# Flamingo block on eight cores: keys' norm chain ahead of q's, projection steps behind the maxima, combine weights sooner, broadcasts two at a time

## The chip, the cores and the metric

One Trainium2 chip, one program on all 8 cores, two of the 16 batches on each. The metric is the device time of the slowest core in microseconds. Each core has TensorE (PE), VectorE (DVE), ScalarE (ACT), GpSimd (POOL) and SyncE (SP), each with an instruction queue of its own; they wait for each other by semaphores.

## What is computed

```python
x = x + tanh(g_xattn) * xattn(layernorm(x), ctx)    # x: (16, 128, 128), ctx: (16, 77, 128)
x = x + tanh(g_ffn)   * ffn(layernorm(x))

def xattn(x, ctx):                                   # 16 heads of 8
    q = rmsnorm((x @ Wq).heads) * q_gamma
    k, v = (ctx @ Wkv).heads;  k = rmsnorm(k) * k_gamma
    return softmax(q @ k.T / sqrt(8)) @ v @ Wproj    # 77 keys

def ffn(x):                                          # 8 experts, 128 -> 512 -> 128, the top 2 count
    probs = softmax(x @ Wg + bg); top_v, top_i = top_k(probs, 2); top_v /= top_v.sum() + 1e-6
    combine = sum of top_v * one_hot(top_i)          # (tokens, 8)
    for e in range(8):
        h = silu(x @ W1[e] + b1[e]) * (x @ W3[e] + b3[e])
        out += combine[:, e] * (h @ W2[e] + b2[e])
```

## The kernel before, in words

Each core holds 256 tokens (two batches `b` of 128), mostly with features on the partitions and tokens in the free dimension. Everything is written out by hand, engine by engine; what an engine does next is the order in its own block.

*Transfers (SP).* `a_sb` (keys' and values' weights, context, q's weights; then x) comes in two transfers, `b_sb` in a third, the output projection `wp_sb` in four. Then 24 loads of expert weights (256 KB each), three ahead. When the combine weights are known, SP writes them (`c_rows`, 8 x 256) to memory and loads one row for each expert back, spread over all partitions (`cbc`, 128 KB each), each load issued when the one ahead of it has landed (L253).

*Front.* k, q and x are centred and projected; the norm of each head is formed as exp(-0.5 ln(mean square + eps)) with one refinement: ScalarE squares (`ksq`, `qsq`), TensorE sums by head (`msk_ps`, `msq_ps`), ScalarE takes logarithm and exponential (`kln`, `ky`, `qln`, `qy`), GpSimd squares that (`kt`, `qt`), VectorE does the rest (`kg`, `ku`, `kn`; `scale_q`, `refine_q`, `finish_q` giving `qS`) and `kbd`, keys laid out in blocks. TensorE runs filler products (`hold`) in between. Then the maxima (`largest(b, r)` on TensorE and VectorE), copies of q by block row (`spread`, ScalarE, L360), the scores, from which the maxima are taken off (`max_rows`, `less_max`), exponentials (`prob`), sums, output projection (`wpg`, `wpc`: the projection times the gate and with its mean taken off; four steps on VectorE, L480 to L484), layernorm, and the turned x2.

*Router (VectorE).* 13 linked steps in `router`, each waiting for the one before: six ahead of `hidden(0)`, then three in each `hidden(t)`. The last gives `cw`, which TensorE turns (L924) ahead of `up_gate(5)`, ScalarE copies to `cT` behind `high(3)` (L432), and SP writes out.

*Experts.* Two units of 128 hidden features are a pair `t`; an expert has two pairs, 16 in all. Products in the experts from 1 on are made of three f32r products (high and low halves, L693 to L695). For pair t: TensorE `up_gate(t)`, three pairs ahead of `down(t)`; ScalarE `silu(t)`; VectorE `hidden(t)`; ScalarE `high(t)` (L422), then the low half on VectorE (`low`, L641) for odd t and on GpSimd (L307) for even t; TensorE `down(t)`. `up_gate(t)` waits for `silu(t-2)` (for t = 5 on). `weigh(e)` multiplies an expert's output by its combine weights, `add(e)` adds it; they are done behind `hidden(t)` for t in `ADDED = (6, 7, 9, 11, 13, 15)`. The outputs of experts e and e+2 share a bank, so `down` of expert e's first pair waits until `weigh(e-2)` has read:

```python
if t % EP == 0 and e >= 2:
    pe.wait_ge(y_read, e - 1)
```

Of the kernel before, what the change touches and what calls it, by code (L numbers as in the profile page):

```python
# [8 lines left out]
NB = BATCHES // CORES  # L9
# [26 lines left out]
A_COLS = dict(wkv=2 * D, ctxT=NB * KP, wq=D, xT=T)  # L36
# [15 lines left out]
XT_AT, WP_AT = A_AT["xT"].start, B_AT["wp"].start  # L52
# [9 lines left out]
HOLD = dict(start=(2 * P,) * 3, norm=(4 * P, 4 * P, 2 * P))  # L62
# [23 lines left out]
def build(nc, in_a, in_b, in_g, in_w, c_rows, out):  # L86
# [3 lines left out]
    with ExitStack() as stack:  # L90
# [3 lines left out]
        def sem(name):  # L94
# [46 lines left out]
        e12, cw = sb("e12", [P, NB, 2, EXPERTS]), sb("cw", [P, NB, EXPERTS])  # L141
# [21 lines left out]
        cT_ps, acc_ps = bank[6][0:EXPERTS, T:2 * T], bank[3][:, 0:T]  # L163
# [9 lines left out]
        a_in, xT_in, b_in, wp_in, g_in, out_done = (  # L173
            sem(n) for n in ("a_in", "xT_in", "b_in", "wp_in", "g_in", "out_done"))
# [34 lines left out]
        ROUTED = 13  # L209
# [15 lines left out]
        def on_vector(t):  # L225
            return EP <= t < PAIRS - 1 and t % 2 == 1
# [33 lines left out]
        def _(pool):  # L260
# [52 lines left out]
        def _(act):  # L313
# [18 lines left out]
            for b in range(NB):  # L332
                act.wait_ge(q_full, b + 1)
                nc.scalar.activation(qsq[:, b, :], q_ps[b], ACT.Square).then_inc(qsq_done, 1)

# [3 lines left out]
            act.wait_ge(msq_full, 1)  # L339
            nc.scalar.activation(qln[:, 0, :], msq_ps[0], ACT.Ln, bias=bias_q[:, 0:1]).then_inc(qln_done, 1)  # L340
            act.wait_ge(kln_done, 1)
            nc.scalar.activation(ky[:, :], kln[:, :], ACT.Exp, scale=-0.5).then_inc(ky_done, 1)
            act.wait_ge(qln_done, 1)
            nc.scalar.activation(qy[:, 0, :], qln[:, 0, :], ACT.Exp, scale=-0.5).then_inc(qy_done, 1)
            act.wait_ge(msq_full, 2)
            nc.scalar.activation(qln[:, 1, :], msq_ps[1], ACT.Ln, bias=bias_q[:, 0:1]).then_inc(qln_done, 1)
            act.wait_ge(qln_done, 2)
            nc.scalar.activation(qy[:, 1, :], qln[:, 1, :], ACT.Exp, scale=-0.5).then_inc(qy_done, 1)
# [89 lines left out]
        def _(dve):  # L438
# [39 lines left out]
            dve.wait_ge(tanh_done, 1)  # L478
            dve.wait_ge(wp_in, 16 * BLK)
            ve.tensor_scalar(wpg[:, :], wp, gates[:, 0:1], None, ALU.mult).then_inc(wpg_done, 1)  # L480
            dve.wait_ge(wpg_done, 1)
            link(ve.tensor_reduce(wsum[:, :], wpg[:, :], AX.X, ALU.add))
            link(ve.tensor_scalar(wmean[:, :], wsum[:, :], 1.0 / D, None, ALU.mult))
            ve.tensor_scalar(wpc[:, :], wpg[:, :], wmean[:, 0:1], None, ALU.subtract).then_inc(wpc_done, 1)  # L484

# [19 lines left out]
            scale_q(0)  # L505
# [3 lines left out]
            refine_q(0)  # L509
# [485 lines left out]
```

## Time and profile before

| | us |
|---|---|
| median of 3 runs | 74.31 (73.94 to 74.40) |
| the profiled execution | 73.97 |
| its span on the slowest core (core 3) | 72.4 |
| spans of cores 0 to 7 | 69.7, 67.9, 70.2, 72.4, 69.1, 70.7, 69.0, 70.3 |
| busy on core 3: TensorE, VectorE, ScalarE, GpSimd | 61.5, 42.2, 45.2, 40.2 |
| chain that ended last: TensorE, DMA | 45%, 41% |

The profiled time is 1.57 us longer than the span of its slowest core. In the timelines a row of a few equal instructions has its first start and the time to the last end; neighbours overlap by about 0.1 us, as an engine starts the next while one drains.

### The profile page before, as it was taken

Reading aid. Unit: us, or ns where it says so; the run is one execution under the profiler, and the core shown is the slowest. Engines: PE = TensorE matmul, PEld = TensorE weight load, DVE = VectorE, ACT = ScalarE, POOL = GpSimd, SP = SyncE. Lnnn points to the kernel's source line nnn. Section 1 sums busy time; section 2 is a strip of 40 time slices with the busy share of each in tenths; the row PEclk is TensorE's granted clock in tenths of the full one; section 3 lists DMA queues with packets and bytes.
Section 4 is the critical chain, followed back from the end, with each engine's and each line's share of the span. In section 5 each row is a group of like instructions: output and inputs, shape, how many; then the busy total and the mean of one; then the engine's idle time right before and its main releaser. Section 6 shows DMA issues by size and latency. Waiting matters only on the chain.

```text
span 72.4 us, 1987 instructions; the slowest of 8 cores (67.9 to 72.4 us)
## 1 busy us (share of the span) xinstructions
PE 61.5 (85%) x551; PEld 52.7 (73%) x551; DVE 42.2 (58%) x129; ACT 45.2 (62%) x107; POOL 40.2 (56%) x46
## 2 busy tenths in 40 slices
PE   0799999999999889999999990599899999994600
PEld 0689954346798659999987990599799999993400
DVE  3914587863455534787747480803979778868040
ACT  1564868875570584899999988058498755670000
POOL 4800063600670389949879999992099994215000
PEclk9999999999999999999999999999999999999999
DMA  0734987887889776867910013061304022130302
GB/s 0 191 102 95 285 171 214 160 271 157 258 156 288 215 187 148 294 195 213 196 46 9 1 36 41 4 58 11 72 9 77 11 62 44 28 69 13 68 9 72
DMA packets 5499, 8.21 MB, mean 113 GB/s; under 512 B 744, under 2 KB 2288, under 8 KB 5488
## 3 DMA queue, kind: packets, MB, share of 16 engines
q1 hardware_dynamic: 5344, 8.07, 45.5%
q8 instruction: 5, 0.08, 0.5%
q14 instruction: 6, 0.05, 0.3%
q10 hardware_dynamic: 144, 0.00, 0.1%
HBM read 7.93 MB, written 0.14 MB: 112 GB/s over the span
## 4 chain that ended last, share of the span: by engine, by line
PE 45%; DMA 41%; DVE 4%; issue 4%; ACT 2%; SPq 0%; DVEq 0%; ACTq 0%
DMA wide<-c_rows 39%; PE bank L698 37%; PE bank L694 2%; PE bank L693 2%; PE bank L695 2%; DMA c_rows<-cT 2%; DVE rden L540 1%; ACT hh L422 1%; PE bank L743 1%; DVE filler L451 1%; DVE early L656 1%; PE bank L786 1%; ACT wide L411 1%; DVE x L557 0%; DVE oT L543 0%
## 5 line engine op out<-in xcount | busy, mean ns | idle before, releaser
L268 POOL TENSOR_TENSOR w_lo<-w_raw,w_hi 128x512 fp32r<-128x512 f32 (+1 forms) x21 | 25.9, 1259 | 6.2 <-DVE w_hi L547 4.4
L411 ACT ACTIVATE wide<-bank,b_sb 128x256 f32<-128x256 f32 x32 | 13.5, 479 | 6.7 <-PE bank L695 6.7
L693 PE MATMUL bank<-x2h,w_hi 128*128 128x256 f32 x56 | 16.2, 289 | 0.2 <-DVE hl L641 0.2
L694 PE MATMUL bank<-x2h,w_lo 128*128 128x256 f32 x56 | 15.6, 279 | 0.0
L695 PE MATMUL bank<-x2l,w_hi 128*128 128x256 f32 x56 | 15.6, 279 | 0.0
L307 POOL TENSOR_TENSOR hl<-wide,hh 128x512 fp32r<-128x512 f32 (+1 forms) x8 | 9.2, 1151 | 8.0 <-ACT hh L422 7.9
L326 ACT CAST w_hi<-w_raw 128x512 fp32r<-128x512 f32 (+1 forms) x19 | 11.5, 615 | 0.0
L693 PEld LDWEIGHTS bank<-x2h,w_hi 128*128 128x128 f32 x56 | 10.5, 188 | 0.8 <-issue 0.7
L631 DVE SCALAR_TENSOR_TENSOR wide<-bank,b_sb,wide 128x256 f32<-128x256 f32 x20 | 8.7, 478 | 3.6 <-PE bank L695 2.3
L694 PEld LDWEIGHTS bank<-x2h,w_lo 128*128 128x128 f32 x56 | 10.5, 188 | 0.0
L695 PEld LDWEIGHTS bank<-x2l,w_hi 128*128 128x128 f32 x56 | 10.5, 187 | 0.0
L693 PE MATMUL bank<-hh,w_hi 128*128 128x256 f32 x26 | 7.5, 289 | 3.4 <-DVE early L664 2.4
L693 PEld LDWEIGHTS bank<-hh,w_hi 128*128 128x128 f32 x26 | 4.9, 188 | 3.9 <-issue 3.9
L694 PE MATMUL bank<-hh,w_lo 128*128 128x256 f32 x26 | 7.3, 281 | 0.0
L695 PE MATMUL bank<-hl,w_hi 128*128 128x256 f32 x26 | 7.3, 281 | 0.0
L698 PE MATMUL bank<-filler 128*128 128x256 f32 (+1 forms) x12 | 5.2, 588 | 2.2 <-DVE bias_k L456 2.2
L631 DVE SCALAR_TENSOR_TENSOR bank<-bank,b_sb,wide 128x256 f32<-128x256 f32 x12 | 5.3, 487 | 1.3 <-ACT wide L411 0.7
L664 DVE TENSOR_TENSOR early<-bank,wide 128x256 f32<-128x256 f32 x7 | 3.0, 421 | 5.2 <-DMA wide<-c_rows 5.2
L364 ACT ACTIVATE wide<-bank 77x512 f32<-77x512 f32 x8 | 4.3, 591 | 2.4 <-PE bank L698 2.4
L698 PEld LDWEIGHTS bank<-filler 128*128 128x128 f32 x12 | 2.9, 259 | 3.5 <-issue 3.1
L422 ACT CAST hh<-wide 128x512 fp32r<-128x512 f32 (+1 forms) x8 | 4.4, 576 | 0.9 <-DVE wide L631 0.9
L695 PEld LDWEIGHTS bank<-hl,w_hi 128*128 128x128 f32 x26 | 4.9, 189 | 0.0
(148 smaller groups left out, 113.6 us busy)
## 6 DMA issues: line engine op xcount, KB each, us to landing
w_raw<-in_w SPq DMA_DIRECT2D x24, 256.0 KB, 3.8
wide<-c_rows SPq DMA_DIRECT2D x8, 128.0 KB, 3.2
a_sb<-in_a SPq DMA_DIRECT2D x1, 270.0 KB, 2.8
a_sb<-in_a SPq DMA_DIRECT2D x1, 128.0 KB, 2.9
out_T<-early SPq DMA_DIRECT2D x1, 128.0 KB, 1.7
b_sb<-in_b SPq DMA_DIRECT2D x1, 116.0 KB, 4.0
wp_sb<-in_b SPq DMA_DIRECT2D x4, 16.0 KB
gates<-in_g ACTq DMA_DIRECT2D x1, 1.0 KB, 3.0
```

The costliest lines, as they stand in the source:

```text
L268: nc.gpsimd.tensor_tensor(w_lo[:, slot(e), s], w_raw[:, e, s], w_hi[:, slot(e), s].bitcast(f32), ALU.subtract).then_inc(lo_done[e], 1)
L307: nc.gpsimd.tensor_tensor(hl[:, t % HB, s], hf[:, t % FFB, s], hh[:, t % HB, s].bitcast(f32), ALU.subtract).then_inc(hl_done, units)
L326: nc.scalar.copy(w_hi[:, slot(e), s], w_raw[:, e, s]).then_inc(hi_done[e], 1)
L364: nc.scalar.activation(probs[:, b, r, :], score[b][r][0:KEYS, :], ACT.Exp).then_inc(probs_done, 1)
L411: nc.scalar.activation(hf[:, t % FFB, k * T:(k + 1) * T], up[t][:, k * T:(k + 1) * T], ACT.Silu, bias=b1[:, 2 * t + k:2 * t + k + 1]).then ...
L422: nc.scalar.copy(hh[:, t % HB, s], gate[t][:, s] if on_vector(t) else hf[:, t % FFB, s]).then_inc(hh_done, units)
L631: ve.scalar_tensor_tensor(out=gate[t][:, s] if on_vector(t) else hf[:, t % FFB, s], in0=gate[t][:, s], scalar=b3[:, 2 * t + k:2 * t + k + ...
L664: ve.tensor_tensor(yt[:, e % 2, :], y_ps[e], cbc[:, e, :], ALU.mult).then_inc(y_read, 1)
L693: nc.tensor.matmul(dst, a_hi, b_hi, start=start, stop=False)
L694: nc.tensor.matmul(dst, a_lo, b_hi, start=False, stop=False)
L695: return nc.tensor.matmul(dst, a_hi, b_lo, start=False, stop=stop)
L698: return nc.tensor.matmul(dst, a, b, start=start, stop=stop, **more)
```

## The change

1. `a_sb`: the order is now context, q's weights, keys' and values' weights, x; the first transfer ends ahead of the values' half, which comes as a fourth transfer, behind `b_sb` (semaphore `v_in`).
2. Front: TensorE makes k's head sum between q(0)'s and q(1)'s projection; ScalarE does k's logarithm, then q(0)'s square, k's exponential, q(1)'s square, then logarithm and exponential of q(0) and of q(1); VectorE finishes keys ahead of q(0); GpSimd makes the second half of `kbd` ahead of q(1)'s square; one filler product of 512 columns less.
3. VectorE: the projection's first two steps go between the third and the last maximum of batch 1, the other two behind it.
4. Router: the comparison and the two products for the combine weights become one step of four small instructions; 11 steps instead of 13.
5. TensorE turns the combine weights ahead of `down(1)` (in bank 7 instead of 6), and `down(2)` waits for their copy; ScalarE copies them in step t = 2 behind its cast instead of in step 4.
6. SP: a broadcast waits for the load before the last, so two are in flight.
7. Pair 14's low half is made on VectorE, and in the last step its high and low half come ahead of `silu(15)` and `hidden(15)`.

```diff
-A_COLS = dict(wkv=2 * D, ctxT=NB * KP, wq=D, xT=T)
+A_COLS = dict(ctxT=NB * KP, wq=D, wkv=2 * D, xT=T)
-HOLD = dict(start=(2 * P,) * 3, norm=(4 * P, 4 * P, 2 * P))
+HOLD = dict(start=(2 * P,) * 3, norm=(4 * P, 2 * P))
-        cT_ps, acc_ps = bank[6][0:EXPERTS, T:2 * T], bank[3][:, 0:T]
+        cT_ps, acc_ps = bank[7][0:EXPERTS, T:2 * T], bank[3][:, 0:T]
-        ROUTED = 13
+        ROUTED = 11
         def on_vector(t):
-            return EP <= t < PAIRS - 1 and t % 2 == 1
+            return EP <= t < PAIRS - 1 and (t % 2 == 1 or t == PAIRS - 2)
# SP
-            sp.dma_start(a_sb[:, 0:XT_AT], in_a[:, 0:XT_AT]).then_inc(a_in, 16)
+            sp.dma_start(a_sb[:, 0:V_AT], in_a[:, 0:V_AT]).then_inc(a_in, 16)
             sp.dma_start(a_sb[:, XT_AT:A_W], in_a[:, XT_AT:A_W]).then_inc(xT_in, 16)
             sp.dma_start(b_sb[:, :], in_b[:, 0:WP_AT]).then_inc(b_in, 16)
+            sp.dma_start(a_sb[:, V_AT:XT_AT], in_a[:, V_AT:XT_AT]).then_inc(v_in, 16)
...
-                if e:
-                    sp.wait_ge(c_in[e - 1], 16)
+                if e >= 2:
+                    sp.wait_ge(c_in[e - 2], 16)
# GpSimd
-            for b in range(NB):
-                pool.wait_ge(qy_done, b + 1)
-                nc.gpsimd.tensor_tensor(qt[:, b, :], qy[:, b, :], qy[:, b, :], ALU.mult).then_inc(qt_done, 1)
-            pool.wait_ge(kbd_done, 1)
+            square_root_q(0)
+            pool.wait_ge(kn_done, 1)
+            pool.wait_ge(row_done, 1)
             nc.gpsimd.tensor_tensor(kbd[:, 1, :, :], kn[:, KEYS:NK].unsqueeze(1).to_broadcast([P, BLK, KEYS]),
...
+            square_root_q(1)
# ScalarE (root_q: logarithm, then exponential)
             nc.scalar.activation(kln[:, :], msk_ps, ACT.Ln, bias=bias_k[:, 0:1]).then_inc(kln_done, 1)
...
+            square_q(0)
             act.wait_ge(kln_done, 1)
             nc.scalar.activation(ky[:, :], kln[:, :], ACT.Exp, scale=-0.5).then_inc(ky_done, 1)
...
+            square_q(1)
+            for b in range(NB):
+                root_q(b)
...
             for t in range(PAIRS):
+                if t == PAIRS - 1:
+                    high(t - 1)
                 silu(t)
-                if t > EP:
+                if EP < t < PAIRS - 1:
                     high(t - 1)
-                if t == 4:
-                    act.wait_ge(cT_full, 1)
-                    nc.scalar.copy(cT[:, :], cT_ps).then_inc(cT_done, 1)
                 for _ in range(EARLY_CASTS if t < EP else 1):
                     if late:
                         split_hi(*late.pop(0))
+                if t == 2:
+                    act.wait_ge(cT_full, 1)
+                    nc.scalar.copy(cT[:, :], cT_ps).then_inc(cT_done, 1)
# VectorE: kg, ku, kn, scale_q(0), kbd, refine_q(0), finish_q(0), scale_q(1), refine_q(1), finish_q(1)
+            for r in range(ROWG - 1):
+                largest(1, r)
             dve.wait_ge(tanh_done, 1)
             dve.wait_ge(wp_in, 16 * BLK)
             ve.tensor_scalar(wpg[:, :], wp, gates[:, 0:1], None, ALU.mult).then_inc(wpg_done, 1)
             dve.wait_ge(wpg_done, 1)
             link(ve.tensor_reduce(wsum[:, :], wpg[:, :], AX.X, ALU.add))
+            largest(1, ROWG - 1)
             link(ve.tensor_scalar(wmean[:, :], wsum[:, :], 1.0 / D, None, ALU.mult))
...
-                lambda: ve.tensor_tensor(e12[:, :, :, :], iota.unsqueeze(1).unsqueeze(1).to_broadcast(pairs),
-                                         topf.unsqueeze(3).to_broadcast(pairs), ALU.is_equal),
-                lambda: ve.tensor_tensor(cw1, e12[:, :, 0, :], wide(topv[:, :, 0], EXPERTS), ALU.mult),
-                lambda: ve.tensor_tensor(cw2[:, :, :], e12[:, :, 1, :], wide(topv[:, :, 1], EXPERTS), ALU.mult),
+                lambda: each_pick(lambda b, k: ve.scalar_tensor_tensor(
+                    out=(cw1, cw2)[k][:, b, :], in0=iota, scalar=topf[:, b, k:k + 1],
+                    in1=topv[:, b, k:k + 1].to_broadcast([P, EXPERTS]), op0=ALU.is_equal, op1=ALU.mult)),
...
             for t in range(PAIRS):
+                if t == PAIRS - 1:
+                    low(t - 1)
                 hidden(t)
-                if on_vector(t - 1):
+                if on_vector(t - 1) and t < PAIRS - 1:
                     low(t - 1)
# TensorE
-            for b in range(NB):
-                mm(q_ps[b], wc[:, :], xT[:, cols(b)]).then_inc(q_full, 1)
+            mm(q_ps[0], wc[:, :], xT[:, cols(0)]).then_inc(q_full, 1)
             pe.wait_ge(head_done, 1)
             pe.wait_ge(ksq_done, 1)
             mm(msk_ps, head_w[:, :], ksq[:, :]).then_inc(msk_full, 1)
+            mm(q_ps[1], wc[:, :], xT[:, cols(1)]).then_inc(q_full, 1)
...
+            pe.wait_ge(v_in, 16)
...
             for t in range(PAIRS):
-                if t == 2:
+                if t + LAG < PAIRS:
+                    up_gate(t + LAG)
+                if t == 1:
                     pe.wait_ge(route_step, ROUTED)
                     pe.wait_ge(silu_done, 6)
                     for b in range(NB):
                         ins = nc.tensor.transpose(cT_ps[:, cols(b)], cw[:, b, :], ident)
                     ins.then_inc(cT_full, 1)
-                if t + LAG < PAIRS:
-                    up_gate(t + LAG)
+                if t == 2:
+                    pe.wait_ge(cT_done, 1)
                 down(t)
                 if t == 2:
-                    pe.wait_ge(cT_done, 1)
                     mm(acc_ps, b2, cT[:, :], start=False, skip_group_check=True).then_inc(base_full, 1)
```

## Rows read from the trace of the kernel before

**Rows 1.** The chain that ended last, in order of time: start us, us, what
```profile
17.81 4.99 PE bank L698 x132
...
38.81 1.39 DMA c_rows<-cT
...
40.26 5.00 DMA wide<-c_rows
...
66.25 3.04 DMA wide<-c_rows
```

**Rows 2.** Timeline of TensorE, core 3: start us, us, engine, line, operation, [idle before <-releaser]
```profile
35.87 1.03 PE L698 MATMUL bank<-wide,w_raw 128*128 128x256 f32 x4
...
36.74 0.38 PE L924 MATMUL bank<-ident_sb,cw 128*8 128x128 f32 x2
...
46.03 0.36 PE L693 MATMUL bank<-hh,w_hi 128*128 128x256 f32 x1 [2.45 <-DVE early L664]
...
66.31 0.36 PE L693 MATMUL bank<-hh,w_hi 128*128 128x256 f32 x1 [0.93 <-POOL hl L307]
...
67.09 1.03 PE L698 MATMUL bank<-wide,w_raw 128*128 128x256 f32 x4
```

**Rows 3.** Timeline of TensorE, core 1
```profile
43.27 0.36 PE L693 MATMUL bank<-hh,w_hi 128*128 128x256 f32 x1 [0.25 <-DVE early L664]
...
63.65 1.03 PE L698 MATMUL bank<-wide,w_raw 128*128 128x256 f32 x4
```

**Rows 4.** Stretch of one broadcast: us, busy time by engine, clock, DMA share, GB/s
```profile
53.20:56.30 3.10, 3.10 (x29) 3.10 (x28) 2.82 (x7) 2.80 (x8) 3.08 (x3) 1.00 0.25 45
```

**Rows 5.** Timeline of ScalarE, core 3
```profile
8.17 0.39 ACT L338 ACTIVATE kln<-bank,bias_k 128x154 f32<-128x154 f32 x1
...
9.11 0.30 ACT L344 ACTIVATE qy<-early 128x128 f32<-128x128 f32 x1
...
11.07 1.28 ACT L360 ACTIVATE q_blk<-qS,of_row 128x128 f32<-128x128 f32 x4 [0.69 <-DVE qS L499]
...
13.96 0.26 ACT L368 CAST mS<-bank 64x128 fp32r<-64x128 f32 x1
...
34.84 0.65 ACT L326 CAST w_hi<-w_raw 128x512 fp32r<-128x512 f32 x1
...
35.35 0.88 ACT L411 ACTIVATE wide<-bank,b_sb 128x256 f32<-128x256 f32 x2
...
36.07 0.75 ACT L422 CAST hh<-wide 128x256 fp32r<-128x256 f32 x2
...
38.39 0.36 ACT L432 COPY cT<-bank 8x256 f32<-8x256 f32 x1
...
39.17 0.82 ACT L411 ACTIVATE wide<-bank,b_sb 128x256 f32<-128x256 f32 x2
...
40.93 0.83 ACT L411 ACTIVATE wide<-bank,b_sb 128x256 f32<-128x256 f32 x2
```

**Rows 6.** Timeline of VectorE, core 3
```profile
10.69 0.28 DVE L499 SCALAR_TENSOR_TENSOR qS<-bank,qg 128x128 f32<-128x128 f32 x1
...
10.89 0.47 DVE L516 TENSOR_TENSOR kbd<-kn,of_row 128x308 f32<-128x308 f32 x1
...
16.82 0.48 DVE L526 TENSOR_REDUCE m_t<-bank 128x4 f32<-128x308 f32 x1 [0.89 <-PE bank L698]
...
17.92 0.29 DVE L534 CAST mS<-bank 128x128 fp32r<-128x128 f32 x1 [0.62 <-PE bank L820]
...
64.13 0.88 DVE L631 SCALAR_TENSOR_TENSOR wide<-bank,b_sb,wide 128x256 f32<-128x256 f32 x2 [0.65 <-PE bank L695]
...
64.92 0.41 DVE L664 TENSOR_TENSOR early<-bank,wide 128x256 f32<-128x256 f32 x1
```

**Rows 7.** Timeline of GpSimd, core 3, near the end
```profile
64.89 1.27 POOL L307 TENSOR_TENSOR hl<-wide,hh 128x512 fp32r<-128x512 f32 x1 [2.97 <-ACT hh L422]
```

**Rows 8.** Instructions on the first transfer's tile, to 8 us: ns min/median/max, first and last start
```profile
L698 PE MATMUL bank<-a_sb,wc x4: 421/421/421, 6.7 to 7.3; 128*128 128x128 f32 x4
```

More of the change, by code:

```diff
@@ L51 @@
 B_AT, B_W = places(B_COLS)
-XT_AT, WP_AT = A_AT["xT"].start, B_AT["wp"].start
+XT_AT, V_AT, WP_AT = A_AT["xT"].start, A_AT["wkv"].start + D, B_AT["wp"].start
 SPLIT = EXPERTS - 2
@@ L140, in build @@
         top, topi = sb("top", [P, NB, 8]), sb("topi", [P, NB, 8], u32)
-        e12, cw = sb("e12", [P, NB, 2, EXPERTS]), sb("cw", [P, NB, EXPERTS])
+        cw = sb("cw", [P, NB, EXPERTS])
         cT = sb("cT", [EXPERTS, T])
@@ L170, in build @@
         y_ps = [bank[6 + e % 2][:, 0:T] for e in range(EXPERTS)]
-        a_in, xT_in, b_in, wp_in, g_in, out_done = (
-            sem(n) for n in ("a_in", "xT_in", "b_in", "wp_in", "g_in", "out_done"))
+        a_in, xT_in, v_in, b_in, wp_in, g_in, out_done = (
+            sem(n) for n in ("a_in", "xT_in", "v_in", "b_in", "wp_in", "g_in", "out_done"))
         w_in = [[sem(f"w_in{e}_{k}") for k in range(NCH)] for e in range(EXPERTS)]
@@ L331, in _, with square_q, root_q @@
             nc.scalar.activation(xsq[:, :, :].rearrange("p b t -> p (b t)"), xc_ps, ACT.Square).then_inc(xsq_done, 1)
-            for b in range(NB):
+            def square_q(b):
                 act.wait_ge(q_full, b + 1)
                 nc.scalar.activation(qsq[:, b, :], q_ps[b], ACT.Square).then_inc(qsq_done, 1)
+            def root_q(b):
+                act.wait_ge(msq_full, b + 1)
+                nc.scalar.activation(qln[:, b, :], msq_ps[b], ACT.Ln, bias=bias_q[:, 0:1]).then_inc(qln_done, 1)
+                act.wait_ge(qln_done, b + 1)
+                nc.scalar.activation(qy[:, b, :], qln[:, b, :], ACT.Exp, scale=-0.5).then_inc(qy_done, 1)
             act.wait_ge(init, 3)
@@ L338, in _ @@
             nc.scalar.activation(kln[:, :], msk_ps, ACT.Ln, bias=bias_k[:, 0:1]).then_inc(kln_done, 1)
-            act.wait_ge(msq_full, 1)
-            nc.scalar.activation(qln[:, 0, :], msq_ps[0], ACT.Ln, bias=bias_q[:, 0:1]).then_inc(qln_done, 1)
+            square_q(0)
             act.wait_ge(kln_done, 1)
             nc.scalar.activation(ky[:, :], kln[:, :], ACT.Exp, scale=-0.5).then_inc(ky_done, 1)
[L343 to L348, printed above, removed]
+            square_q(1)
+            for b in range(NB):
+                root_q(b)
             act.wait_ge(pool_init, 1)
@@ L513, in _ @@
                                     op0=ALU.add, op1=ALU.mult).then_inc(kn_done, 1)
-            finish_q(0)
+            scale_q(0)
             dve.wait_ge(kn_done, 1)
@@ L517, in _ @@
                              of_row[:, :].unsqueeze(2).to_broadcast([P, BLK, KEYS]), ALU.mult).then_inc(kbd_done, 1)
+            refine_q(0)
+            finish_q(0)
             scale_q(1)
@@ L528, in largest @@
                                  AX.X, ALU.max, negate=True).then_inc(max_done[b], 1)
-            for b in range(NB):
-                for r in range(ROWG):
-                    largest(b, r)
+            for r in range(ROWG):
+                largest(0, r)
+            for r in range(ROWG - 1):
+                largest(1, r)
+            dve.wait_ge(tanh_done, 1)
+            dve.wait_ge(wp_in, 16 * BLK)
+            ve.tensor_scalar(wpg[:, :], wp, gates[:, 0:1], None, ALU.mult).then_inc(wpg_done, 1)
+            dve.wait_ge(wpg_done, 1)
+            link(ve.tensor_reduce(wsum[:, :], wpg[:, :], AX.X, ALU.add))
+            largest(1, ROWG - 1)
+            link(ve.tensor_scalar(wmean[:, :], wsum[:, :], 1.0 / D, None, ALU.mult))
+            ve.tensor_scalar(wpc[:, :], wpg[:, :], wmean[:, 0:1], None, ALU.subtract).then_inc(wpc_done, 1)
             dve.wait_ge(mT_full, 3)
@@ L590, in each_batch, with each_pick @@
                 return ins
+            def each_pick(op):
+                hold()
+                for b in range(NB):
+                    for k in range(2):
+                        ins = op(b, k)
+                return ins
             def after_exp():
@@ L594, in after_exp @@
                 return ve.tensor_reduce(s4[:, :], ex, AX.X, ALU.add)
-            pairs = [P, NB, 2, EXPERTS]
             router = [
@@ L720, in _ @@
             pe.wait_ge(wc_done, 1)
-            for b in range(NB):
-                mm(q_ps[b], wc[:, :], xT[:, cols(b)]).then_inc(q_full, 1)
+            mm(q_ps[0], wc[:, :], xT[:, cols(0)]).then_inc(q_full, 1)
             pe.wait_ge(head_done, 1)
```

10 lines of the change are left out of this document (1 added, 9 removed).

## The prediction

> **What bounds the kernel now.** I read the chain of waits in order of time first, then each engine's timeline around the places where it leaves TensorE, then the same places on the cores that end early. All numbers are of core 3, the slowest, unless another is named.
>
> The reader is to see three things. First, the last third of the chain is no arithmetic: the copy of the turned combine weights ends at 38.75, the write to memory takes 1.39, and then eight broadcast loads follow, each issued only when the one ahead has landed: the first 5.00, the last landing at 69.29 [rows 1]. DMA holds 41% of the chain. TensorE has ended its last product at 68.12 by then [rows 2], so the loads hold the end by about 1.1 us.
>
> Second, the same loads stop TensorE once before: it sits idle 2.45 us until 46.03 [rows 2], because expert 2's down product reuses the bank that `weigh(0)` must have read, and `weigh(0)` needs the first broadcast. On core 1 that first load came sooner: the idle time there is 0.25, and TensorE runs from 43.27 to 64.68, 21.41 us, against 22.09 us on core 3 for the same work (46.03 to 68.12) [rows 2, 3]. Core 1's span ends 3.22 us behind its TensorE (67.9 less 64.68), core 3's 4.28 (72.4 less 68.12). So core 1 shows the kernel without its load chain.
>
> Third, ahead of 36 us no load waits anywhere on the chain; it goes through the norms, ScalarE's copies of q and TensorE's attention products.
>
> **Two loads at a time.** During one broadcast the DMA engines are busy 0.25 of the time [rows 4]: most of its 3.1 us is latency. Two in flight thus should give nearly two per 3.1 us. The chain of eight becomes four pairs, about 5.0 + 3 x 3.3 = 15 us, and ends near 53 instead of 69.3; weights 2 to 7 are then all early. The spare 1.06 at the end (4.28 less 3.22) goes: **-1.06**. The 0.68 that core 3 loses between 46.03 and 68.12 against core 1 goes too (second and third weigh were late): **-0.68**. The Trainium skill's page "DMA: Bandwidth & Descriptors", section "Rules for kernel authors", speaks against it: two transfers side by side serialize, since both spread over the same 16 engines. By that rule at its strictest the eight loads would take as long as now, which is the second rival; the share of 0.25 says that what serializes is a quarter.
>
> **Combine weights sooner.** The router falls from 13 linked steps to 11, both after the tenth in `hidden(1)`, so the weights are there by about 34.6 to 35.2 (four small instructions of at most 0.28 in a row). TensorE reaches the transposes behind `up_gate(4)`, at about 35.9 (where the down products now start [rows 2]) instead of 36.74. Two of them take 0.38 [rows 2], so the copy on ScalarE can start at 36.4 and end at 36.76 (0.36 [rows 5]), against 38.75: 2.0 us sooner. The write goes at 36.8, the first broadcast at 38.3.
>
> This isn't free. The copy now stands in ScalarE's queue behind one cast that ends at 35.49 [rows 5] and must wait until 36.4 for TensorE. Behind it are queued `silu(3)`, which started at 35.35 and now starts at 36.66, 1.3 later, `high(2)` and all the rest. `silu(3)` holds `up_gate(5)` (now 37.55, 0.7 late), and ScalarE has no idle time to catch up: its step without a copy is 1.76 (39.17 to 40.93), with the 36.66 start and steps of 1.85, 1.76 and 1.76, `silu(6)` starts at 42.0, `high(5)` 0.72 behind it (as 36.07 against 35.35) and ends at 43.4 [rows 5]; VectorE's `low(5)` to 44.1; `weigh(0)` 0.42 to 44.5; TensorE goes on 0.25 after it, at 44.75. The first broadcast has 5.8 us (38.3 to 44.1) to land, more than the 5.00 of now, so it is hidden; if it took 7 the stall would be whole. TensorE resumes at 44.75 instead of 46.03: **-1.28**. Ends: 0 if the paired first loads take 7 us, -2.05 if ScalarE's wait costs nothing (TensorE then gets there at 43.98).
>
> TensorE's new wait on the copy ahead of `down(2)` (behind it: that product, the bias product and all experts) is met at 36.8, before 38.4. The bias product was waiting for the copy at 39.1 and no longer does.
>
> **The tail.** For pair 14 the low half moves from GpSimd (1.27 [rows 7]) to VectorE (about 0.68), and both casts go ahead of pair 15's work. TensorE waited 0.93 for it [rows 2]. What is late next is `weigh(5)`, which frees the bank for `down(14)`: it ran at 64.92 to 65.33 behind `hidden(15)` at 64.13 [rows 6], and both slip 0.1 for the new step ahead of them. TensorE can start 0.25 behind it, at 65.66 instead of 66.31: **-0.65** (ends 0 and -0.93). VectorE's own sums end at 67.1, still ahead of TensorE's end (67.4).
>
> **The front.** Keys' chain moves ahead: k's head product loses q(1)'s product ahead of it (passes 0.21 apart there [rows 8]: 0.4 sooner), so ky comes about 0.5 sooner. But q pays: its squares now stand behind k's logarithm and around ky. Step by step: k's logarithm 7.78 (8.17 less 0.4), `square_q(0)` 8.08 to 8.36, TensorE's sum to 8.84, `root_q(0)` 8.93, its exponential at 9.39, which was 9.11 [rows 5]: 0.28 later. GpSimd is free for it at once where it was busy with keys, so the square is only 0.08 later (10.27); then VectorE has kbd (0.47) in front of q's refinement and `finish_q(0)` ends at 11.16 instead of 10.97 [rows 6]. Keys' kbd, last at 11.36 before, is ready at 10.57. So the first maxima products start about 0.27 sooner, at 11.35 instead of 11.62, even though one filler product less stands there.
>
> Who needs which? From 11.07 on ScalarE runs without a break: four copies of q(0), a cast, four copies of q(1), then the maxima's rows at 13.96 [rows 5], and TensorE's `less_max` and all exponentials hang on that. That run starts with q(0), not with the maxima. So the front follows `finish_q(0)`: **+0.20**, with ends of -0.27 (if the maxima decide) and +0.35 (if q's whole 0.28 comes through).
>
> Costed at nothing: the first two projection steps (0.78 together) lie between the third and the last maxima of batch 1, where VectorE is idle 0.89; the other two (0.54) before the copy at 17.92, idle 0.62 [rows 6]. If that cover goes, 0.1 to 0.3 is paid. GpSimd's second q square behind kbd is 0.7 later, but VectorE asks for it only at 11.4. The first transfer without values lands sooner, but TensorE is busy with filler until 4.8 anyway; its product of values waits for a fourth transfer, issued near 2.4, until 6.5 at most, and is reached at 9.1. Everything behind on the SP queue is one issue later; weights run three ahead and nobody waits for them.
>
> **Sum.** -1.06 - 0.68 - 1.28 - 0.65 + 0.20 = -3.47. Against the profiled execution (73.97, span 72.4): span 68.9, time 70.5. The median of before, 74.31, lies 0.34 above that execution; the loads' luck by core makes that spread, and with them off the chain I keep 70.5.
>
> **Rivals.**
> - *ScalarE's wait and q's delay cost nothing*, because the slack of later steps takes them up: -2.05 and -0.27 in the sum, time 69.3 (69.3 to 69.9). For it: TensorE stands still there anyway. Against: `up_gate(5)` asks for `silu(3)` in the same step.
> - *Two in flight are no faster than one.* Then eight loads still take 29.0 us (40.26 to 69.29) and only start 2.0 sooner: they end at 67.3, 3.1 to the end, span 70.4, time 72.0. For it: the first loads, 5.00 here, are slow for a reason that no row shows. Against: the share of 0.25.
> - *Slower: TensorE's clock.* Passes at 6.7 to 7.3 took 0.421 [rows 8], those of the same width at 36.74 two in 0.38 [rows 2], so the start runs at the lower of the two levels (1.2 GHz) although 1.00 is shown as granted. The new order leaves TensorE idle some 0.4 at 8.1 and 0.5 before 11.35. If it fell back there, the unbroken product run of 4.99 from 17.81 [rows 1] would double: +5.0, time 75.5. It decides only if it lasts for over 3.5 us of products. Against: after 2.45 us of idle at 43.6 the products go on at 0.12 apart. The skill's page "TensorE: Matmul & The Clock Gate", section "Part 1: The HAM clock gate (the "warmup" mystery)", says that idleness halves the clock; that this 2.45 did not is what the trace shows.
> - *No effect:* the first pair lands past 46 and the tail meets another late step: 73.3 to 74.3.
>
> **Chances.** Forecast 0.60 (70.0 to 71.2); costs vanish 0.17; loads serialize 0.14; no effect 0.05; clock 0.04. The 80% range takes in the rival on each side: 69.3 to 72.1. This kernel can't tell changes under 1% (73.6 to 75.1). Faster 0.91, same 0.05, slower 0.04.
>
> **What would show it.** Two broadcasts in flight and the last landed before 56; the copy of the combine weights near 36.8, with ScalarE idle 0.9 ahead of it; `silu(3)` near 36.7; TensorE's idle time ahead of expert 2's down product 0.5 to 1.0 instead of 2.45; no wait for GpSimd before `down(14)` but a short one for `weigh(5)`; copies of q(0) at 11.2 to 11.3, maxima at 12.2; span ending 3.2 behind the last product. I am wrong if the chain still goes through the broadcasts, if q(0)'s copies come clearly before 11.0, or if passes behind 11 us are twice as long.

## The result, and the profile after

The changed kernel is faster: ratio 0.9562 to the kernel before, 95% interval 0.9491 to 0.9633. Five executions took 70.73, 70.95, 71.19, 75.15 and 75.18 us. The ratio rests on the first three (median 70.95); in the other two some cores ran for a while at TensorE's lower clock, which is a point of its own below. Forecast were 70.5 and 69.3 to 72.1.

The profiled execution is the one of 75.15. The cores' view of it (span and mean granted clock) says which cores can be compared:

```profile
core 0: 68.4 us, clock 1.000
core 1: 70.8 us, clock 0.976
core 2: 73.6 us, clock 0.930
core 3: 68.8 us, clock 0.996
core 4: 68.6 us, clock 0.995
core 5: 70.8 us, clock 0.976
core 6: 71.0 us, clock 0.976
core 7: 68.8 us, clock 0.997
```

Cores 0, 3, 4 and 7 kept their clock and took 68.4 to 68.8. I read core 3 (68.8, before 72.4), the core of all rows before. In the three executions of the ratio the slowest core took 69.1, 69.3 and 69.6.

**The end.** The chain in order of time, where it went through nine transfers before [rows 1]. The two lines are the long attention run and the last product; none of its 358 pieces on the way to the last instruction is a broadcast:

```profile
17.76 4.99 PE bank L718 x132
...
64.68 0.88 PE bank L718 x4
```

SyncE's timeline (start, time to the end of the last) shows the write and the eight broadcasts issued, 10.64 us from the first to the last:

```profile
36.73 0.30 SPq L250 DMA_DIRECT2D c_rows<-cT  x1
38.27 10.64 SPq L255 DMA_DIRECT2D wide<-c_rows  x8
```

The view of the tile `c_rows` gives issue to landing for the eight broadcasts (the write has no landing there):

```profile
DMA to landing us min/median/max: 2.8/3.1/3.4
```

The last is issued by 48.9 and so lands by 52.3, where it was 69.29. On this core two in flight take no longer each than one did (the same view of the kernel before has 2.9, 3.2 and 5.0). In the windows (columns as in [rows 4]) the rate is nearly double the 45 GB/s of one load at a time, while the DMA share only goes from 0.25 to 0.30:

```profile
47.00:50.00 3.00, 3.00 (x28) 3.00 (x27) 2.23 (x5) 2.70 (x7) 3.00 (x3) 1.00 0.30 85
```

**The combine weights and the stall.** ScalarE's timeline, against [rows 5]: the copy came at 38.39 and now at 36.30, after 0.86 of idle time; `silu(3)` was at 35.35 and is at 36.57.

```profile
36.30 0.36 ACT L446 COPY cT<-bank 8x256 f32<-8x256 f32 x1 [0.86 <-PE bank L947]
36.57 0.82 ACT L420 ACTIVATE wide<-bank,b_sb 128x256 f32<-128x256 f32 x2
```

TensorE's timeline, against [rows 2]: the transposes, `up_gate(5)` held by `silu(3)`, expert 2's down product with 0.20 of idle time where it had 2.45, the product behind the tail's wait (0.38 where it was 0.93), and the last product:

```profile
35.83 0.38 PE L947 MATMUL bank<-ident_sb,cw 128*8 128x128 f32 x2
...
37.53 0.36 PE L713 MATMUL bank<-x2h,w_hi 128*128 128x256 f32 x1 [0.46 <-ACT wide L420]
...
44.55 0.35 PE L713 MATMUL bank<-hh,w_hi 128*128 128x256 f32 x1 [0.20 <-DVE early L682]
...
63.73 0.36 PE L713 MATMUL bank<-hh,w_hi 128*128 128x256 f32 x1 [0.38 <-DVE early L682]
...
64.52 1.03 PE L718 MATMUL bank<-wide,w_raw 128*128 128x256 f32 x4
```

VectorE's `weigh(0)` and `weigh(5)`, which release expert 2's down product and the one behind the tail's wait. Neither waits for a load:

```profile
43.89 0.41 DVE L682 TENSOR_TENSOR early<-bank,wide 128x256 f32<-128x256 f32 x1
...
63.06 0.41 DVE L682 TENSOR_TENSOR early<-bank,wide 128x256 f32<-128x256 f32 x1
```

GpSimd has nothing left near the end, where it made pair 14's low half [rows 7].

**The front.** TensorE on core 3: four filler instructions (two to a product) where six stood, and three idle times that the kernel before did not have:

```profile
8.17 0.46 PE L718 MATMUL bank<-early,head_w 128*128 128x128 f32 x2 [0.22 <-ACT early L341]
...
9.35 1.46 PE L718 MATMUL bank<-filler 128*128 128x512 f32 x4
11.13 0.80 PE L718 MATMUL bank<-kbd,qS 32*128 32x308 f32 x8 [0.32 <-DVE qS L502]
12.50 1.08 PE L718 MATMUL bank<-q_blk,kn 32*77 32x512 f32 x4 [0.57 <-ACT q_blk L369]
```

ScalarE and VectorE, against [rows 5] (`qy` 9.11, first copies 11.07) and [rows 6] (`finish_q(0)` 10.69):

```profile
9.19 0.31 ACT L347 ACTIVATE qy<-early 128x128 f32<-128x128 f32 x1
...
11.07 1.28 ACT L369 ACTIVATE q_blk<-qS,of_row 128x128 f32<-128x128 f32 x4 [0.61 <-DVE qS L502]
```
```profile
10.69 0.29 DVE L502 SCALAR_TENSOR_TENSOR qS<-bank,qg 128x128 f32<-128x128 f32 x1
```

**The clock.** Core 2 has the same front, 0.27 later (idle 0.35, 0.32, 0.57), and then loses its clock. Its windows:

```profile
12.00:14.00 2.00, 1.43 (x9) 0.35 (x5) 1.83 (x5) 2.00 (x8) 0.72 (x1) 1.00 0.87 227
14.00:15.00 1.00, 1.00 (x9) 0.66 (x8) 0.00 (x0) 0.47 (x3) 0.55 (x1) 0.59 0.92 254
15.00:20.00 5.00, 5.00 (x34) 2.91 (x33) 2.36 (x8) 1.51 (x4) 0.00 (x0) 0.50 0.79 207
20.00:25.00 5.00, 5.00 (x80) 3.04 (x73) 1.16 (x4) 2.44 (x5) 2.55 (x2) 0.56 0.76 176
25.00:30.00 5.00, 4.71 (x97) 3.92 (x90) 2.85 (x5) 1.52 (x6) 0.56 (x1) 1.00 0.86 231
```

In each row the last three numbers are the granted clock, the DMA share and GB/s. The granted clock is 0.50, the lower level (1.2 GHz), from about 14 to 24, and core 2's span is 4.8 longer than core 3's. Cores 1, 5 and 6 fell only in 18 to 22 (0.56 to 0.59) and are 2.0 to 2.2 longer.

### The profile page after: what moved, and what is told of

Same layout as the page of the kernel before. It is cut to its first block, busy times and chain, and to the rows that moved or that the text cites. A ratio compares the mean times of both kernels' runs of the same rounds, so it can differ in the third digit from the quotient of the medians.

```text
span 73.6 us, 1985 instructions; the slowest of 8 cores (68.4 to 73.6 us)
## 1 busy us (share of the span) xinstructions
PE 65.3 (89%) x549; PEld 54.7 (74%) x549; DVE 42.9 (58%) x132; ACT 45.2 (61%) x107; POOL 39.1 (53%) x45
## 4 chain that ended last, share of the span: by engine, by line
PE 79%; DVE 7%; issue 5%; ACT 3%; POOL 1%; DVEq 0%; ACTq 0%; POOLq 0%
PE bank L718 37%; PE bank L713 14%; PE bank L715 13%; PE bank L714 13%; ACT q_blk L369 2%; DVE rden L553 1%; PE bank L764 1%; ACT wide L420 1%; DVE filler L462 1%; DVE wide L649 1%; POOL kt L283 1%; DVE early L674 1%; PE bank L841 1%; PE bank L807 1%; DVE early L682 0%
## 5 line engine op out<-in xcount | busy, mean ns | idle before, releaser
L649 DVE SCALAR_TENSOR_TENSOR wide<-bank,b_sb,wide 128x256 f32<-128x256 f32 x18 | 7.9, 480 | 3.1 <-ACT wide L420 1.8
L313 POOL TENSOR_TENSOR hl<-wide,hh 128x512 fp32r<-128x512 f32 (+1 forms) x7 | 7.9, 1134 | 3.0 <-ACT hh L431 3.0
L649 DVE SCALAR_TENSOR_TENSOR bank<-bank,b_sb,wide 128x256 f32<-128x256 f32 x14 | 6.2, 487 | 4.1 <-PE bank L715 2.3
L718 PE MATMUL bank<-filler 128*128 128x256 f32 (+1 forms) x10 | 4.4, 588 | 2.2 <-DVE bias_k L467 2.2
L718 PE MATMUL bank<-q_blk,kn 32*77 32x512 f32 x16 | 5.1, 973 | 0.6 <-ACT q_blk L369 0.6
L529 DVE TENSOR_REDUCE m_t<-bank 128x4 f32<-128x308 f32 x8 | 3.4, 471 | 3.5 <-PE bank L718 3.5
L718 PEld LDWEIGHTS bank<-mS,pick 32*77 32x77 f32 x32 | 3.0, 245 | 3.1 <-issue 3.0
L718 PE MATMUL bank<-mS,pick 32*77 32x128 f32 x32 | 5.2, 487 | 0.0
```

Source lines behind the costliest of these rows:

```text
L313: nc.gpsimd.tensor_tensor(hl[:, t % HB, s], hf[:, t % FFB, s], hh[:, t % HB, s].bitcast(f32), ALU.subtract).then_inc(hl_done, units)
L529: ve.tensor_reduce(m_t[:, b, SLOT * r:SLOT * r + BLK], max_ps[b][r][:, 0:BLK * KEYS].rearrange("p (i t) -> p i t", i=BLK), AX.X, ALU.max, ...
L649: ve.scalar_tensor_tensor(out=gate[t][:, s] if on_vector(t) else hf[:, t % FFB, s], in0=gate[t][:, s], scalar=b3[:, 2 * t + k:2 * t + k + ...
L718: return nc.tensor.matmul(dst, a, b, start=start, stop=stop, **more)
```

## The experiments

Twelve kernels; all compute the whole result. They ran in three sets, on three chips. The quicker executions of the kernel before took 72.2 to 73.1 on the first chip, 72.3 to 73.2 on the second and 72.9 to 73.9 on the third, so kernels of one set are compared first. They are quicker than the 73.9 to 74.4 that the forecast and the ratio 0.9562 start from, so in the sets the same change is worth less: 0.9784 with its filler back, on the second chip. For the clock I count, over all executions of a kernel, the cores with a mean granted clock under 0.985 and call them low; the others kept their clock. The kernel before has 42 low cores of 240, the changed one 6 of 40.

### Set 1: parts alone, each on the kernel before

**Two at a time, alone.**

```diff
-                if e:
-                    sp.wait_ge(c_in[e - 1], 16)
+                if e >= 2:
+                    sp.wait_ge(c_in[e - 2], 16)
```

> The kernel before with one edit: a broadcast waits for the load before the last. Theory (a load is mostly latency, two overlap): the loads end before 57 instead of 69.3, the span ends 3.2 us behind TensorE's last product, the stall of about 2.4 us ahead of expert 2's down product stays because the first load is issued as late as before: 1.1 + 0.7 = 1.7 us less, 72.2, ratio 0.977. Rival (two in flight share one path and are no faster): eight loads still take 29 us, ratio 1.00.

Measured: 73.09, 73.91, 75.10, 75.26, no ratio; in every execution one or two cores were low (6 of 32). The 1.7 us of the forecast don't show: the two quickest executions are no better than those of the kernel before on this chip (72.18 to 73.13), and how much of that is the clock's stays open. All loads were issued by 52.3, and the chain no longer ends through them. The stall stayed. On core 3 of the profiled execution the product behind it, in the timeline of TensorE, and the windows around it:

```profile
45.30 0.36 PE L693 MATMUL bank<-hh,w_hi 128*128 128x256 f32 x1 [2.16 <-DVE early L664]
```
```profile
44.00:46.00 2.00, 0.70 (x6) 0.73 (x7) 1.21 (x4) 0.45 (x1) 2.00 (x2) 1.00 0.13 44
46.00:48.00 2.00, 2.00 (x14) 2.00 (x13) 1.19 (x4) 0.58 (x2) 2.00 (x3) 0.62 0.35 109
48.00:50.00 2.00, 2.00 (x12) 2.00 (x12) 1.28 (x3) 1.25 (x3) 0.86 (x1) 0.53 0.36 113
50.00:54.00 4.00, 4.00 (x37) 4.00 (x36) 2.22 (x6) 2.98 (x7) 1.74 (x2) 1.00 0.24 70
```

The stall does cost TensorE's clock, here on cores 3 and 4; cores 2 and 5, where TensorE was busy for only 4.05 and 3.88 of the 6 us from 44 on, kept it. The prediction's argument from one core that kept it does not hold.

**Combine weights sooner, alone** (the 11 router steps, the transposes and the copy; loads still one at a time).

```diff
-        ROUTED = 13
+        ROUTED = 11
...
-                if t == 2:
+                if t == 1:
                     pe.wait_ge(route_step, ROUTED)
...
-                if t == 4:
+                if t == 2:
                     act.wait_ge(cT_full, 1)
```

> The kernel before with the router's 11 steps, the transposes ahead of down(1) and the copy in ScalarE's step 2, loads one at a time. Theory: the copy ends 2.0 us sooner, the chain of eight loads of 29 us still ends the kernel, 2.0 us sooner: 72.0, ratio 0.973. Rival (ScalarE's wait for the transposes, 0.9 us, and silu(3) 1.2 us late are what counts): ratio 0.99 or above.

Measured: 72.01 median of five (71.90 to 72.15, one 73.46), ratio 0.9882 (0.9787 to 0.9977). No core of 40 lost its clock. The profiled execution is the one of 73.46; its stall is 0.67, and by its chain the loads are again what the kernel ends on:

```profile
DMA wide<-c_rows 40%; PE bank L703 36%; DMA c_rows<-cT 3%; PE bank L698 2%; PE bank L700 2%; PE bank L699 2%; DVE rden L540 1%; PE bank L748 1%; DVE filler L451 1%; DVE early L661 1%; PE bank L791 1%; ACT cT L435 1%; DVE oT L543 0%; DVE x L557 0%; PE bank L825 0%
```

The time is the 72.0 expected for loads that start 2.0 sooner, one at a time, but the ratio is not the 0.973: it lies between the theory's and the rival's, as the kernel before took 72.2 to 73.1 here and not 74. The agreement of the time is luck; the gain is under half of the 2.0.

**The tail, alone.**

```diff
-            return EP <= t < PAIRS - 1 and t % 2 == 1
+            return EP <= t < PAIRS - 1 and (t % 2 == 1 or t == PAIRS - 2)
...
+                if t == PAIRS - 1:
+                    low(t - 1)
                 hidden(t)
```

> The kernel before with pair 14's low half on VectorE and ahead in the last step. Theory: TensorE's wait ahead of down(14) falls by 0.5 to 0.65, but the eighth load lands 1.1 us behind TensorE's last product on the slowest core, so the time stays: ratio 0.995 to 1.00. Rival (the tail counts in full whatever the loads do): ratio 0.991 and the span 0.6 us shorter on every core.

Measured: 74.46 median of five (73.28 to 76.74), no ratio, 9 of 40 cores low. In the profiled execution TensorE waits 0.42 ahead of `down(14)` where it was 0.93, the last product ends at 68.07 and the span at 72.7, 4.6 later, behind the loads: on that core TensorE's gain at the end buys nothing. On core 1 TensorE idled 2.42 and then had 0.69 and 0.50 as granted clock in 46 to 48 and 48 to 50, as above.

**The front, alone** (transfers, norm chains, projection steps and the shorter filler).

```diff
-HOLD = dict(start=(2 * P,) * 3, norm=(4 * P, 4 * P, 2 * P))
+HOLD = dict(start=(2 * P,) * 3, norm=(4 * P, 2 * P))
...
+            mm(q_ps[1], wc[:, :], xT[:, cols(1)]).then_inc(q_full, 1)
```

> The kernel before with the first transfer without values, the new order of the norm chains on all engines, the projection's steps behind the maxima and one filler product less. Theory (q's finish decides, not the maxima): first copies of q within 0.2 us of before, time 74.0 to 74.5, ratio 1.00. Rival (maxima decide): 0.3 to 0.5 us less, ratio 0.995. Rival on the clock: in part of the executions single cores show a lower granted clock (0.93 to 0.98) and are 2 to 5 us longer, which the kernel before doesn't show.

Measured: 75.08 median of four (74.81 to 75.68), ratio 1.0356 (1.0151 to 1.0561): slower. 11 of 32 cores were low, two or three in each execution. The granted clock of the slowest core (2) falls in the same place as on core 2 above; the 40 slices are 1.84 us each:

```profile
PEclk9999999955555799999999999999999999999997
```

Of the three low cores of this execution core 0 fell there too, in 18 to 22, and core 7 only behind the stall, in 46 to 50. So the front brings a fall of its own; that the kernel before shows no low clock was wrong (8 of 64 cores on this chip). The question for the second set was which part of the front does it.

### Set 2: one thing changed in the changed kernel

**The filler product of 512 columns put back.**

```diff
-HOLD = dict(start=(2 * P,) * 3, norm=(4 * P, 2 * P))
+HOLD = dict(start=(2 * P,) * 3, norm=(4 * P, 4 * P, 2 * P))
```

> The changed kernel with the filler product of 512 columns put back behind the values' product. Theory (TensorE's idle time ahead of the maxima's products and ahead of the scores lets the clock fall in part of the executions): its own time is the changed kernel's within 0.2 us (filler would end at 11.2 where the products started at 11.1), and fewer cores, or none, show a clock under 0.98. Rival (the lower clock has nothing to do with the filler): cores fall as often as in the changed kernel, about 6 of 40.

Measured: 71.03 median of six (70.89 to 71.62), ratio 0.9784 (0.9696 to 0.9872), and 0 of 48 cores low. TensorE on the slowest core (4) has six filler instructions again and no idle time behind them:

```profile
9.79 2.31 PE L718 MATMUL bank<-filler 128*128 128x512 f32 x6
12.04 0.80 PE L718 MATMUL bank<-kbd,qS 32*128 32x308 f32 x8
12.93 1.08 PE L718 MATMUL bank<-q_blk,kn 32*77 32x512 f32 x4
```

The filler costs nothing that shows: 71.03 with it, 70.95 without in the three executions that kept the clock, on another chip.

**No filler there at all.**

```diff
-HOLD = dict(start=(2 * P,) * 3, norm=(4 * P, 2 * P))
+HOLD = dict(start=(2 * P,) * 3, norm=())
```

> The changed kernel with no filler product at all behind the values' product, so TensorE is idle from about 9.4 to 11.1. Theory on the clock: most cores of most executions fall to the lower level during the attention stage, mean clock 0.93 to 0.98, spans 2 to 5 us longer. Rival (idle time there does nothing): spans and clock as in the changed kernel, 68.8.

Measured: 79.88 median of six (76.28 to 79.96); 45 of 48 cores low, and in five of the six executions the slowest core's span is 78.2 or 78.3, some 9 us longer where 2 to 5 were expected. TensorE's timeline and windows on core 1 (span 78.2):

```profile
10.70 0.80 PE L718 MATMUL bank<-kbd,qS 32*128 32x308 f32 x8 [1.61 <-DVE qS L502]
12.06 1.63 PE L718 MATMUL bank<-q_blk,kn 32*77 32x512 f32 x4 [0.57 <-ACT q_blk L369]
```
```profile
12.00:14.00 2.00, 1.94 (x8) 0.40 (x8) 1.20 (x4) 1.61 (x5) 1.26 (x1) 0.62 0.77 192
14.00:34.00 20.00, 20.00 (x200) 14.31 (x200) 6.37 (x16) 5.96 (x15) 3.10 (x3) 0.50 0.78 203
34.00:38.00 4.00, 3.88 (x24) 3.54 (x23) 1.14 (x5) 2.26 (x7) 3.01 (x3) 0.70 0.57 184
```

With the filler whole, shortened and gone, 0 of 48, 6 of 40 and 45 of 48 cores lose their clock; on this one chip the shortened filler has 13 of 80, in the kernels with the late copy and with single loads below. That is the cause of the two executions at 75: idle time of TensorE that the shorter filler uncovered. The Trainium skill's page "TensorE: Matmul & The Clock Gate", section "Part 1: The HAM clock gate (the "warmup" mystery)", says that the clock is set by how busy TensorE has recently been. The trace agrees in so far as no single long pause is needed: on core 2 of the changed kernel no idle time ahead of the fall is over 0.57.

The traces also show which cores are at risk. In the four traced kernels with the short filler (the changed one, the front alone, and the two below), TensorE's first two passes of q's projection, which start by 6.7, took 0.63 to 0.64 on 14 of the 32 cores and 0.38 to 0.55 on the other 18; two passes in 0.38 are the higher level, so the 14 cores were still at the lower one. Seven of the 14 fell in 14 to 26, and none of the 18. With no filler at all quick passes don't protect: in its trace cores 0 to 3 and 5 had them and fell.

**The copy of the combine weights behind `silu(3)` instead of ahead of it.**

```diff
                 silu(t)
+                if t == 3:
+                    act.wait_ge(cT_full, 1)
+                    nc.scalar.copy(cT[:, :], cT_ps).then_inc(cT_done, 1)
...
-                if t == 2:
-                    act.wait_ge(cT_full, 1)
-                    nc.scalar.copy(cT[:, :], cT_ps).then_inc(cT_done, 1)
```

> The changed kernel with ScalarE's copy of the combine weights behind silu(3) instead of ahead of it. Theory (the wait of 0.86 us for the transposes stands in front of silu(3) and makes it 1.2 us late; the 0.46 us that TensorE waits for silu(3) and the late weigh(0) come from it): silu(3) starts at 35.3 again, the copy ends at 36.7 as now, TensorE comes to expert 2's down product 0.5 to 0.6 us sooner, 0.5 us off the span. Rival (the copy's wait costs nothing, something else holds weigh(0)): span within 0.1 us of the changed kernel.

Measured: 70.14 in the one execution in which no core lost its clock, 71.77 to 74.80 in the other five (6 of 48 cores low). Of the cores that kept their clock the median span is 67.9 to 68.2 in every execution, against 68.7 to 69.1 in the changed kernel. ScalarE on core 5, whose front is 0.44 later than core 3's above (first copy of q at 11.51):

```profile
35.73 0.88 ACT L420 ACTIVATE wide<-bank,b_sb 128x256 f32<-128x256 f32 x2
36.73 0.36 ACT L441 COPY cT<-bank 8x256 f32<-8x256 f32 x1
```

`silu(3)` no longer waits, and the copy is 0.43 later than on core 3, which is what the front is late: it comes at the same point. ScalarE's wait costs 0.8 by these medians and 0.9 by 71.03 of the same set, more than the 0.5 expected.

**One load at a time in the changed kernel.** (The first diff, backwards.)

> The changed kernel with the loads one at a time again. Theory: the chain of eight loads (29 us from 38.3) ends the kernel at a span of 70.4, 1.5 us over the changed kernel; ratio to the kernel before 0.97 to 0.975. Rival (weights by single loads are early enough once they start 2 us sooner): same as the changed kernel, ratio 0.956.

Measured: 75.43 median of four (75.22 to 77.24), ratio 1.037 (1.0202 to 1.0537), 7 of 32 cores low. The clock's fall, which every execution shows on one to three cores, covers in the time what the loads do. The traces of single cores still show it: core 3 of the profiled execution kept its clock (1.000) and took 71.5, and its chain ends through the eight loads, of which these are the first and the last:

```profile
39.26 4.77 DMA wide<-c_rows
...
65.36 3.07 DMA wide<-c_rows
```

They take 29.2 us, as expected, but start 1.0 later, as the write took 2.31. On the other cores that kept their clock in this execution the span is 68.0 to 69.6, as with pairs: it depends on the core whether the loads end last.

### Set 3: with the filler whole, so that the clock holds

**Filler whole and copy behind `silu(3)`** (the two diffs above together).

> The changed kernel with the filler product of 512 columns back and ScalarE's copy of the combine weights behind silu(3). Theory (the two edits act in different stages and add up): spans of 68.1 to 68.6 as in the kernel with the late copy, no core under a clock of 0.98 as in the kernel with the filler back, every execution 70.1 to 70.5. Rival (the late copy also lets the clock fall, at the wait for expert 2's down product): about 1 core in 8 low, executions up to 74.

Measured: 70.38 median of six (70.27 to 70.92), ratio 0.9601 (0.9547 to 0.9654), 0 of 48 cores low. It is the best version that was run: at least as quick as the changed kernel's three best executions, in all of its own.

**The old front** with everything else of the change (transfers, norm chains, projection steps, `kbd` and filler as before).

> The kernel before with the loads in pairs, the combine weights sooner and the tail, and with the front of before (transfers, norm chains, projection, filler). Theory (the new order of the front moves q's finish by nothing): time 70.9 to 71.2, that of the changed kernel with its filler back, no low clock. Rival (the front gains 0.3 to 0.5): 71.3 to 71.6.

Measured: 70.66 median of four (70.45, 70.51, 70.80; one 71.72 with two cores low), ratio 0.9625 (0.9545 to 0.9706). The front earns nothing; the three executions without a low core lie below theory and rival, so it rather costs.

**The old tail** (third diff, backwards; filler whole).

> The changed kernel with its filler back and pair 14's low half on GpSimd again, in the old place. Theory: TensorE waits about 0.9 us for it ahead of down(14) again and nothing else hides that now: 0.5 to 0.65 longer than with the tail, 71.5 to 71.7. Rival (another step of the tail is as late): the same 71.0.

Measured: 71.52 median of four (71.38, 71.40, 71.64; one 72.95 with a core low), ratio 0.9725 (0.9646 to 0.9803). TensorE's idle time ahead of `down(14)` is back at [rows 2]'s size; below it GpSimd's low half:

```profile
64.78 0.36 PE L709 MATMUL bank<-hh,w_hi 128*128 128x256 f32 x1 [0.91 <-DVE early L680]
```
```profile
63.37 1.27 POOL L313 TENSOR_TENSOR hl<-wide,hh 128x512 fp32r<-128x512 f32 x1 [2.99 <-ACT hh L431]
```

The row names VectorE as what ended the wait, but that is `weigh(6)`, which this product doesn't need. The low half ends at 64.64, and the product starts 0.14 behind it; in the kernel before it was 0.15 (66.16 and 66.31).

From the start of the product ahead of it to this one's are 1.19 here and 0.66 in the changed kernel: the tail is worth 0.53. The executions without a low core are 0.9 above the old front's (71.40 against 70.51); 0.5 of it is the tail, and 0.4 is left for the front, to its debit.

**One load at a time, filler whole.**

> The changed kernel with its filler back and the loads one at a time. Theory: without low clocks the chain of eight loads (27 to 29 us from 38.3) is to be seen: slowest core 69.7 to 70.8, time 71.5 to 72.4. Rival (single loads are early enough): 71.0.

Measured: 71.14, 72.38, 75.18, 76.20, no ratio, 6 of 32 cores low. In the first of these, without a low clock, the chain ends through the loads. The first and the last of the eight:

```profile
38.87 4.66 DMA wide<-c_rows
...
63.44 3.04 DMA wide<-c_rows
```

The last lands at 66.48, and the span is 69.5, under the 69.7 to 70.8 expected. Once the weights are 2 us sooner, pairs are worth little when the loads are quick (71.14 against 71.03 for pairs, on another chip). The 72.38 says nothing of the loads: its slowest core (70.8) is the low one, and the other seven took 69.5 at most. What pairs take away is the late cores. With the weights sooner and pairs, none of 233 cores that kept their clock took over 70.5 (the changed kernel and the five others with filler); with the weights sooner and single loads 4 of 91 did (up to 73.9), and of the kernel before 31 of 198.

Why cores of this kernel lose their clock with the filler whole stays open. A late first load would bring back the stall, but no trace was taken of the executions at 75.18 and 76.20.

## Why the prediction was right, and where it was wrong

Its sum, on core 3, against the profiled traces: TensorE resumes at expert 2's down product 1.48 sooner (forecast 1.28 less 0.20 = 1.08); from there to the last product's end it takes 21.00 instead of 22.09, 1.09 less (forecast 0.68 + 0.65 = 1.33); and the span ends 3.25 behind that instead of 4.28, 1.03 less (forecast 1.06). Together 3.60 where 3.47 was forecast, span 68.8 where 68.9 was. Part of this agreement is luck, as the points on the front and on the loads say. The sum also starts from an execution in which core 3's loads were late.

- **Two at a time.** Right: the loads leave the chain, landed by 52.3. The share of 0.25 did say that the rest was latency: the rate went from 45 to 85 GB/s at 0.30. The rival in which they serialize is out. The row of the Trainium skill's page "DMA: Bandwidth & Descriptors", section "Rules for kernel authors", that the prediction weighs against this term is written for two transfers to disjoint halves of the partitions; two whole broadcasts of 128 KB did not serialize here. The two terms, 1.06 and 0.68, are the price on a core with late loads, as core 3 was: with the weights sooner, single loads ended a kernel at 69.5 in one trace and at 71.5 in another. Of the 0.24 that the second stretch lacks, the tail explains 0.10; the other 0.14 falls on the 0.68.
- **Weights sooner.** Right nearly to the instruction, for a front that is not late: copy 36.30 (36.4), `silu(3)` 36.57 (36.66), `up_gate(5)` 37.53 (37.55), first broadcast 38.27 (38.3), `weigh(0)` 43.89 (44.1), expert 2's down product 44.55 (44.75). One sign was missed: the idle time ahead of that product was to be 0.5 to 1.0 and is 0.20. The rival that ScalarE's wait is free is out as well: without the wait the kernel is 0.8 to 0.9 faster, where the two ends of that term were 0.77 apart.
- **The tail.** The mechanism was right, `weigh(5)` is late next; the size was 0.53 to 0.55 and not 0.65, since TensorE resumes 0.26 behind `weigh(5)`, as forecast, but `weigh(5)` ends 0.40 behind the start of the product ahead and not 0.31.
- **The front.** The size is off: forecast +0.20. On core 3 the copies of q start at 11.07 in both kernels, but that is luck of the clock: TensorE comes to the first transfer's tile at 4.87 or 4.88 on every core of both kernels, and then some cores run their passes at the lower level for longer than others. On core 3 they were slow past 7.3 before (421 ns each [rows 8]) and quick from 6.9 after. Core 5 was slow up to 7.7 or beyond in both, and there the copies come 0.34 later:

```profile
11.17 1.28 ACT L360 ACTIVATE q_blk<-qS,of_row 128x128 f32<-128x128 f32 x4 [0.69 <-DVE qS L499]
```
```profile
11.51 1.28 ACT L369 ACTIVATE q_blk<-qS,of_row 128x128 f32<-128x128 f32 x4 [0.60 <-DVE qS L502]
```

  The step that was sized too small is q's exponential: 0.42 later on core 5 (9.63 against 9.21) and not 0.28. From the first product of q's projection to the first copy are 4.02 to 4.50 on the eight cores before and 4.35 to 4.85 after, means 4.24 and 4.66. The old front in set 3 gives 0.4 in time. All three lie near or over the forecast's upper end of 0.35.
- **The projection steps** were free, as costed: they end at 17.71, and VectorE's copy of the maxima rows, which `less_max` needs, starts at 17.87, where it was 17.92.
- **The median.** 70.95 and not 70.5: the forecast took core 3 at 68.9 for the slowest. With the loads off the chain the cores lie close together, and the slowest of eight (core 1, 0 or 3) took 69.1 to 69.6.
- **The clock: the failing step.** The prediction said that "after 2.45 us of idle at 43.6 the products go on at 0.12 apart" and took that as what speaks against the rival, to which it gave 0.04. One core that keeps its clock proves nothing: in set 1 the same stall let the clock fall on other cores. The rival's price agrees, 75.5 against 75.15 and 75.18, but not by its own working: the long product run was to double, from 4.99, and took 6.58 on core 2. The clock fell from about 14 on, so most of the 4.8 was lost ahead of that run, which starts at 21.07 instead of 17.76. Its chance was wrong: it came in two of five executions, and in 13 of the 14 executions of the three other kernels with this filler, where a part of the falls is the stall's. The kernel before falls as well (42 of 240), by all that the runs show for the most part at the stall: with the weights sooner and the old front and filler, 2 of 72 (0 of 40 with single loads, 2 of 32 with pairs). The change takes that cause away and brings in one of its own.

What stays open: why of two cores with the same idle times and the same slow passes one falls and the other does not; and the old front with the late copy, which was not run and would be the next kernel to try.

## What to carry to other kernels

A chain of small transfers that each wait for the one before was bound by latency here at a DMA share of 0.25: with two in flight it left the chain. What that is worth in time depends on whether the chain ended last on the slowest core. An engine that waits for a result delays all that is queued behind; put the wait behind the work that is ready. Filler products are not free to shorten: count TensorE's idle time around them, look at the granted clock of every core in several executions, and never conclude from one core that an idle time is harmless.

## What the hardware showed that I had not expected

- After idle times of 0.35, 0.32 and 0.57 us within 5 us, each far shorter than the 2.45 that core 3 survived, the granted clock went from 1.00 to 0.50 for 10 us, in some of the executions and on some of the cores. With 0.85 us more of filler in the gap it did so on none of 48.
- Cores of one execution differ in how long their first passes run at the lower level (q's projection, two passes in 0.38 or in 0.64), and that moves all that follows by up to 0.8 us: the first copies of q came at 10.73 on core 0 and at 11.52 on core 6.
- Once fallen, it stayed at 0.50 through 20 us in which TensorE was busy without a break, from 14 to 34 in the kernel without filler; in set 1 it was back by 50, some 4 us after it fell.
- Passes in the first 7 us can run at the lower level while 1.00 is shown as granted: the 128x128 passes of q's projection took 421 ns in the kernel before [rows 8] and, at the same time on the same core, 273 to 337 after.
